# Zero matmuls beside two late experts, B rows spread earlier, and states 9 to 15 placed one by one

## What was changed

Bank assignments: the B rows go to banks 0 and 5, which the experts' gates used, and the inputs of the later states to banks 2 and 3. The B rows of states 9 to 15 are spread after the down product of step 13 (the sixth expert of the second half, e = 5), and not after the last residual. Four zero matmuls of 256 columns, which add nothing, go ahead of the down products of steps 12 and 15. On VectorE the inputs and states 9 to 15 are placed one by one between the stages of the second half's chain.

```diff
@@ class Experts
+    def pe_add_idle(self, pe, times):
+
+        for _ in range(times):
+            pe.matmul(self.ps[:, self.DOWN, 0:KD * P], self.mem.idle[:, 0:P], self.mem.idle[:, 0:KD * P], start=False,
+                      stop=False)
@@ class StateSpace
-    B_ROWS, GROUP = (2, 3), 4
-    INPUTS_BESIDE, INPUTS_AFTER = (SUMS, SMALL), (0, 5)
+    B_ROWS, GROUP = (0, 5), 4
+    INPUTS_BESIDE, INPUTS_AFTER = (SUMS, SMALL), (2, 3)
@@ dve_input_apart
         if s >= AFTER + 2:
             dve.wait_ge(self.state_ready, s - 1)
+        elif self.INPUTS_AFTER[s % 2] == Experts.DOWN:
+            dve.wait_ge(self.norm_ready, SUBS)
+        else:
+            dve.wait_ge(self.act_ready, STEPS)
@@ tensor: after_down
                     if e == 3:
                         ssm.pe_gates(pe, 0)
+                    if e == 5:
+                        pe.wait_ge(moe.gate_read, STEPS)
+                        ssm.pe_spread_b(pe, FIRST_GROUP)
+                        ssm.pe_spread_b(pe, FIRST_GROUP + 1)
@@ tensor: the steps
                 after_up(s)
+                if s in WARM_BESIDE:
+                    moe.pe_add_idle(pe, 4)
                 moe.pe_down(pe, *divmod(s, EXPERTS))
...
             ssm.pe_mean(pe, 1)
-            pe.wait_ge(moe.residual, SUBS)
-            ssm.pe_spread_b(pe, FIRST_GROUP)
-            ssm.pe_spread_b(pe, FIRST_GROUP + 1)
             gather(0, 1)
             ssm.norm.variance(pe, 1)
@@ vector
+            given = functools.partial(ssm.dve_input, dve, 0)
+            state = functools.partial(ssm.dve_state, dve, 0)
+            given(AFTER)
             moe.dve_residual(dve, 1)
+            state(AFTER)
             ssm.norm.centre(dve, 1)
-            states(AFTER, AFTER + 2)
+            given(AFTER + 1)
+            state(AFTER + 1)
+            given(AFTER + 2)
             ssm.norm.scale(dve, 1)
-            states(AFTER + 2, AFTER + 4)
+            state(AFTER + 2)
+            given(AFTER + 3)
+            state(AFTER + 3)
             for j in range(CONV - 1):
                 ssm.dve_tap(dve, 1, j)
+            given(AFTER + 4)
             ssm.dve_u(dve, 1)
-            states(AFTER + 4, STATES)
+            state(AFTER + 4)
+            given(AFTER + 5)
+            state(AFTER + 5)
             ssm.dve_z(dve, 1)
+            given(AFTER + 6)
+            state(AFTER + 6)
             ssm.dve_delta(dve, 1)
+WARM_BESIDE = (EXPERTS + 4, STEPS - 1)
```

More of the change, by code:

```diff
@@ L1 @@
+import functools
 from contextlib import ExitStack
@@ L1624, in phase_rest @@
         ssm.norm_ready, last.norm_ready, ssm.share_kept = moe.residual, ssm.residual, moe.share_kept
+        ssm.act_ready = moe.act_ready
         block = ctx.enter_context(nc.Block())
```

## The computation

```python
h = tok(x)
h = h + delta_rule_attention(layernorm(h))
# experts: 8 of them, top 2 weighted, computed densely
y = einsum('nef,ehf->neh', silu(g) * up, W_down); h = h + einsum('neh,ne->nh', y, w_full)
# state-space layer on layernorm(h): d_inner 512, 16 states per channel
xi, res = split(x @ W_in); u = silu(conv4(xi) + conv_b)
delta_r, B, C = split(u @ W_x); delta = softplus(delta_r @ W_dt + b_dt)
h_t = exp(delta * A) * h_{t-1} + delta * B_t * u;   y_t = sum_n h_t[n] * C_t[n]
out = (y + u * D) * silu(res) @ W_out
# last: tanh(layernorm(h) @ w @ a1 @ a2 + bias), added to h
```

## Baseline

| | |
|---|---|
| time, median of 3 runs | 303.35 us (301.02 to 305.61) |
| profiled execution: its time | 305.03 us |
| its span, slowest core (core 6) | 303.2 us |
| spans of all cores | 297.8 to 303.2 us |
| busy: PE, DVE, ACT, POOL | 82%, 63%, 51%, 25% |
| DVE scan of one state, L1527 | 1211 ns, x32 |
| DVE input of one state, L1517 | 693 ns, x23 |

### Its profile

One profiled execution on the slowest core, in us unless ns is written; L12 is line 12 of the kernel. 1 busy time (PEld: TensorE's weight loads), 2 busy tenths in 40 slices (PEclk: granted clock), 3 DMA queues, 4 the chain that ended last, 5 costly groups with the idle time before them and its releaser, 6 DMA issues.

```text
span 303.2 us, 5961 instructions; the slowest of 8 cores (297.8 to 303.2 us)
## 1 busy us (share of the span) xinstructions
PE 249.2 (82%) x2414; PEld 202.7 (67%) x2414; DVE 192.4 (63%) x386; ACT 155.5 (51%) x355; POOL 75.2 (25%) x93
## 2 busy tenths in 40 slices
PE   8888867845895499689999999994969989977883
PEld 5757656745684178688999999983968535644252
DVE  0024899996999334314536125569994897999931
ACT  1124976643309637635272217459850665949603
POOL 0010586000000000024323032034751324455500
PEclk9999999955599789799999999999695799999795
DMA  7999999100000000009800000044000005300000
GB/s 173 343 305 339 300 321 306 61 0 4 2 1 2 0 4 2 2 11 224 317 6 1 2 2 1 4 113 164 2 0 0 0 0 132 150 1 0 19 0 17
DMA packets 6891, 25.27 MB, mean 83 GB/s; under 512 B 896, under 2 KB 1856, under 8 KB 5968
## 3 DMA queue, kind: packets, MB, share of 16 engines
q1 hardware_dynamic: 6864, 24.90, 26.6%
HBM read 24.60 MB, written 0.29 MB: 82 GB/s over the span
## 4 chain that ended last, share of the span: by engine, by line
PE 25%; DVE 10%; issue 8%; POOL 5%; DMA 4%; ACT 2%; POOLq 0%; ACTq 0%; DVEq 0%; SPq 0%
PE ps_layers L1113 7%; PE ps_layers L1101 6%; POOL scratch L1567 5%; DVE scratch L1527 3%; DVE scratch L1462 3%; DMA w_up_early<-b_c 2%; DMA b_c<-scratch 2%; PE ps_layers L1087 2%; PE ps_layers L1333 2%; PE ps_layers L1071 1%; PE ps_layers L1347 1%; PE ps_layers L118 1%; PE ps_layers L135 1%; PE ps_layers L1313 1%; DVE ps_layers L1502 1%
## 5 line engine op out<-in xcount | busy, mean ns | idle before, releaser
L1442 ACT ACTIVATE scratch<-scratch 128x124 f32<-128x124 f32 x128 | 38.1, 388 | 6.0 <-DVE scratch L1527 3.5
L1527 DVE TENSOR_TENSOR_SCAN scratch<-scratch,ps_layers 128x512 f32<-128x512 f32 x32 | 38.6, 1211 | 0.0
L1333 PE MATMUL ps_layers<-scratch,const 128*128 128x512 f32 x64 | 33.9, 657 | 2.0 <-POOL scratch L1567 2.0
L755 DVE SCALAR_TENSOR_TENSOR scratch<-scratch,vec 128x256 f32<-128x256 f32 x72 | 30.2, 482 | 5.7 <-ACT scratch L589 4.4
L1220 POOL TENSOR_TENSOR scratch<-scratch 128x512 f32<-128x512 f32 x16 | 20.6, 1308 | 47.5 <-DVE scratch L1194 44.0
L1567 POOL TENSOR_TENSOR scratch<-scratch,w_up_early 128x512 f32<-128x512 f32 x16 | 18.5, 1157 | 30.4 <-DVE scratch L1527 19.8
L413 PE MATMUL ps_layers<-scratch 128*128 128x256 f32 x96 | 22.1, 382 | 3.0 <-DMA scratch<-in_Wkqv 1.5
L1113 PE MATMUL ps_layers<-scratch 128*128 128x128 f32 x128 | 18.2, 302 | 7.3 <-DVE scratch L1203 7.3
L1333 PEld LDWEIGHTS ps_layers<-scratch,const 128*128 128x128 f32 x64 | 11.7, 203 | 16.6 <-POOL scratch L1567 8.2
L1113 PEld LDWEIGHTS ps_layers<-scratch 128*128 128x128 f32 x128 | 17.1, 215 | 7.7 <-DVE scratch L1203 7.7
L413 PEld LDWEIGHTS ps_layers<-scratch 128*128 128x128 f32 x96 | 17.7, 190 | 5.9 <-DMA scratch<-in_Wkqv 1.9
(11 more groups left out here) (205 smaller groups left out, 503.7 us busy)
## 6 DMA issues: line engine op xcount, KB each, us to landing
scratch<-in_Wkqv SPq DMA_DIRECT2D x1, 3072.0 KB, 18.6
scratch<-in_x_and_W SPq DMA_DIRECT2D x4, 512.0 KB, 7.4
w_up_early<-in_W_up SPq DMA_DIRECT2D x4, 512.0 KB, 20.5
w_down_early<-in_W_down SPq DMA_DIRECT2D x4, 512.0 KB, 22.2
scratch<-in_W_up SPq DMA_DIRECT2D x4, 512.0 KB, 10.0
scratch<-in_W_down SPq DMA_DIRECT2D x4, 512.0 KB, 11.8
scratch<-in_Wg SPq DMA_DIRECT2D x1, 1024.0 KB, 20.5
scratch<-in_Wo SPq DMA_DIRECT2D x1, 1024.0 KB, 24.4
```

The costliest lines, as they stand in the source:

```text
L755: dve.scalar_tensor_tensor(own, padded[n % 2][:, kind * SEQ:(kind + 1) * SEQ, j:j + L], tap_weight(kind, n, j), own, ALU.mult, ALU.add).th ...
L1333: pe.matmul(self.ps[:, self.SUMS, :], self.mem.cst["ident"], self.weighed[(i * STATES + n) % Y_BUFFERS].rearrange("p a b -> p (a b)"), sta ...
L1442: a = act.activation(out[:, c, :, 1:L], self.delta[i].rearrange("p c (q l) -> p c q l", l=L)[:, c, :, 1:L], ACT.Exp, scale=self.neg_a[:, w ...
L1527: dve.tensor_tensor_scan(state, self.factor[s % FACTORS].rearrange("p a b -> p (a b)"), self.input_bank(s), 0.0, ALU.mult, ALU.add).then_i ...
```

## Measured

Change in run time: -1.2%.

| | before | after |
|---|---|---|
| time, median | 304.5 us (301.02 to 305.82, 9 runs) | 299.91 us (298.09 to 302.42, 9 runs) |
| ratio after / before, 95% interval | | 0.9882 (0.9849 to 0.9914) |
| spans of all cores, profiled execution | 297.8 to 303.2 us | 294.0 to 297.6 us |
| busy DVE | 192.4 us | 194.3 us |

What follows compares the result with a forecast made beforehand. VectorE was taken to set the pace while idling for late TensorE steps. Waits of 6.0 us removed, less 0.5 us for a new wait before z, gave a 5.5 us gain and 297.8 us, range 295.0 to 301.0.

Steps and rivals of the forecast that it cites:

- VectorE sets the pace and idles because TensorE is late, by the B rows ahead of the variance and by a halved clock.: Last expert to second half's first state: VectorE paces but waits on TensorE; B rows take 3.35 us, clock granted 0.50.
- Input and state 9 fit into the waits around the residual, 15 into the softplus wait, and the waits before the first inputs and scale go.: Around residual, input 9 fills 0.69 us, state 9 1.21; 15, 1.9 us, fills softplus wait of 2.11; 1.15 and 1.04 go.
- A small new wait before z, 0.5 us.: Before z, TensorE must squeeze in one gather and the delta projection, so VectorE waits 0.5 us anew.
- 6.0 us less 0.5 makes 5.5 us, which VectorE's unbroken work carries to the end.: From the filled waits to the end of the states VectorE works without a break, so the 5.5 us gain survives.
- The zero matmuls probably hold the clock.: Before the last down product, zero matmuls fill 1.7 of TensorE's 2.70 us idle gap, so the clock probably holds.
- They cost 1.7 us and could delay the last down product by up to 0.9 us, about even.: Zero matmuls take four times 0.43 us; last down product starts up to 0.9 us late but lasts 1.95, not 2.68.
- The rows' transfers start about 4 us earlier, and the buffers hide the rest.: In the second half, row transfers start about 4 us earlier and five state buffers hide the rest.

## Review

### Why the prediction was right in direction and too large in size

Main cause, shown: between the last expert's activation product and delta times u of the second half, VectorE waited five or six times for short steps of other engines. The change fills or removes most of these waits. That stretch fell from 29.4 us (mean of the cores, 27.8 to 30.7) to 26.0 us on every core; before and behind it the means moved by 0.6 us, less than the cores differ among themselves, and not at all. That 3.3 us is 1.1% of the time; the kernel gained 1.2% (ratio 0.988, 0.985 to 0.991). Two parts make it up: with the B rows moved alone the stretch took 27.8 us on average, and with the new places of the states on top of that, still without zero matmuls, 26.0 us. The kernel's time shows a gain only with both parts: the B rows alone gave a ratio of 1.001 (0.996 to 1.006), both parts 0.984 (0.976 to 0.992).

- *VectorE sets the pace and idles because TensorE is late, by the B rows ahead of the variance and by a halved clock.* Right. With the B rows moved alone, the waits for the B rows (0.4 to 1.2 us) and for the root of the variance (up to 1.0 us) disappeared and the stretch fell by 1.6 us on average. The largest part of that, 0.9 us, is a shorter wait for the last down product, which now ran at the full clock on every core. (The products stand behind the sixth expert, not the fifth.)
- *Input and state 9 fit into the waits around the residual, 15 into the softplus wait, and the waits before the first inputs and scale go.* Right: 1.64, 1.31, 1.15, 1.04 and 2.11 us became 0.42, 0, 0, 0 and 0.26 us. With only VectorE's old order put back into the changed kernel the stretch took 27.2 us on seven of eight cores against 26.0.
- *A small new wait before z, 0.5 us.* It measured 0.34 us.
- *6.0 us less 0.5 makes 5.5 us, which VectorE's unbroken work carries to the end.* This is the step that was mis-sized, by two terms. First, VectorE's own work was put down as unchanged by the move. It was not: scale rose from 0.43 to 1.23 us, the softplus maximum from 0.69 to 1.46 us and the taps from 4.58 to 4.96 us, 1.95 us in all, because each now started right behind a GpSimd weighing that reads SBUF too. With the weighings beside scale and the maximum held back these two took 0.41 and 0.69 us, the stretch fell by another 1.6 us to 24.4 us, and the kernel took 0.979 of the time of before (0.973 to 0.985). For the taps, 0.4 us of the 1.95, the cause is argued only: two weighings ran beside them before and after and were never held back. Second, the waits were read on the slowest core of one execution, whose clock was at 0.51 over the 10 us from 228 to 238 us: it waited 8.0 us, the mean of the cores is 6.55 us. From that core alone the gain in this stretch is 4.7 us (30.74 to 26.03), on average 3.3 us. The waits themselves gave more than forecast on that core: its idle time fell by 6.7 us, among them 0.7 us ahead of the convolution's output u, which the sum did not count and input 13 now fills.
- *The zero matmuls probably hold the clock.* The clock did hold, on all eight cores, but not by them, so this step came out by luck. Without them the changed kernel kept 1.00 on all cores from the last down product to the taps and the same 26.0 us. Added alone to the kernel before, they left three of eight cores with a low clock, and brought 0.6% (ratio 0.994, 0.990 to 0.998). What the step overlooked is that the B rows, 1.82 us of products placed among the last experts, fill TensorE's idle time ahead of the last down product by themselves: from 2.4 to 3.65 us before to 0.6 to 2.0 us in two kernels without zero matmuls, on whose 16 cores the product took 2.05 us throughout. Further on, ahead of the taps, the places of the states count too: in the old order TensorE idled 2.5 us before the input projection and the clock then fell on three of eight cores with the B rows moved alone; in the new order it idled 1.6 us and the clock fell on none.
- *They cost 1.7 us and could delay the last down product by up to 0.9 us, about even.* The four took 1.89 us, but the product was not delayed: it started 0.71 us after the start of the activation product in both traces.
- *The rows' transfers start about 4 us earlier, and the buffers hide the rest.* Right for the slowest core: the copy of the second half's rows is issued 18.5 us behind the start of the last down product instead of 22.7; the mean before was 21.3, so 2.8 us. From delta times u to the last add the means are equal, 43.7 us.

The page "SBUF — State Buffer" of the Trainium skill, section "Who interferes with whom", says that a VectorE instruction with two SBUF inputs contends with a GpSimd instruction that reads SBUF, and that one with at most one SBUF input, outside the two-port modes, does not. The traces agree: scale and the maximum, both inputs in SBUF, stretched, while the state inputs with one operand in PSUM (L1528) took 667 to 696 ns all 23 times, though GpSimd worked beside 19 of them.

Open: why B rows hold the clock at that place more surely than zero matmuls. With the zero matmuls alone the idle time ahead of the last down product was 1.9 us on all cores, and three of eight had a low clock; with the B rows alone it was 0.6 to 2.0 us and none had. Part of the answer may lie one product earlier: with the zero matmuls alone TensorE also idled 0.9 us ahead of the down product of step 14 on seven of eight cores, and with the B rows not at all. But the eighth core lacked that gap and had a low clock too. No run took the length of the idle time and the kind of the products apart.

### What to carry to other kernels

When work is slid into the waits of an in-order engine, look at what the other engines do at the new times: an operation that reads only SBUF can nearly triple beside GpSimd (scale here, from 0.43 to 1.23 us), so put there one with an operand in PSUM, or let GpSimd wait. Size a gain on all cores, not on the slowest core of one execution, whose waits are enlarged by its own low clock. And before a filler for TensorE is kept, take it out of the final kernel once: another part of the change may have made it idle weight.

### What the runs showed of the hardware

Two VectorE operations with both inputs in SBUF lost most of the length of a GpSimd operation that began just before them: scale started 0.14 us behind a weighing of 1.09 us and took 0.80 us longer; the maximum started 0.18 us behind one and took 0.77 us longer. In this kernel it was already so elsewhere: the nine inputs of the first states, both operands in SBUF (L1502 before), took 686 ns at least and 1624 ns at most.

The granted clock falls core by core: in one execution of the kernel before, TensorE stood at 1.2 GHz (granted 0.50) for all of 230 to 236 us on two cores while on another it was at 2.4 GHz throughout. In the second half's states, too, it falls on some cores and not on others, and the time goes with it: from delta times u to the last add a core of the changed kernel took 42.8 us with no time at 0.50 (cores 2 and 3), 43.7 us with 7.7 us at 0.50 (core 7) and 46.0 us with 11.2 us (core 6). Since the kernel's time is that of the slowest core, this can hide a gain of 1 us in the mean of the cores.
